# Context rows handed over transposed in a key and value projection

**Profile.** How to read it: one execution, slowest core, us unless ns; L and a number is a source line. 1 busy time by engine, 2 the same in 40 slices (tenths; PEclk the granted TensorE clock), 3 DMA queues, 4 the chain that set the end, 5 groups by cost and what they waited for, 6 DMA issues and landing times. The chain is left out here.

```text
span 2319.2 us, 36903 instructions
## 1 busy us (share of the span) xinstructions
PE 2215.4 (96%) x12966; PEld 1919.8 (83%) x12966; DVE 1169.4 (50%) x2420; ACT 1049.5 (45%) x2243; POOL 316.3 (14%) x379
## 2 busy tenths in 40 slices
PE   7999999999999997999999999898999999998789
PEld 6888888888888776999989889898998999876567
DVE  4211111111111276777767767676676777644654
ACT  4111111111111254676756757576676767743543
POOL 0000000000000012022040401304013040000100
PEclk9999999999999998999999999999999999999899
DMA  6212222221211484102020020200202000385242
GB/s 218 82 56 80 63 72 63 72 76 60 81 61 49 148 288 177 49 15 96 15 93 19 11 97 19 88 20 21 87 20 93 15 15 10 107 288 178 76 67 91
DMA packets 138125, 187.74 MB, mean 81 GB/s; under 512 B 23617, under 2 KB 103745, under 8 KB 135905
## 3 DMA queue, kind: packets, MB, share of 16 engines
q1 hardware_dynamic: 137952, 185.54, 24.0%
HBM read 132.04 MB, written 53.48 MB: 80 GB/s over the span
## 5 line engine op out<-in xcount | busy, mean ns | idle before, releaser
L1112 DVE TENSOR_TENSOR probsT_part<-psum,probsT_part 128x512 fp32r<-128x512 f32 x544 | 375.9, 691 | 310.7 <-ACT probsT_part L1040 309.8
L966 PE MATMUL psum<-probsT_part,values_part 128*128 128x256 f32 x3264 | 499.0, 289 | 9.3 <-DVE probsT_part L1112 9.3
L941 PE MATMUL psum<-keysT_part,queries 128*128 128x512 f32 (+1 forms) x1728 | 489.8, 408 | 13.2 <-issue 9.2
L966 PEld LDWEIGHTS psum<-probsT_part,values_part 128*128 128x128 f32 x3264 | 451.1, 190 | 51.3 <-DVE probsT_part L1112 15.1
L1040 ACT ACTIVATE probsT_part<-psum 128x512 fp32r<-128x512 f32 x544 | 325.1, 598 | 347.3 <-PE psum L953 347.3
L1032 ACT ACTIVATE scores<-scores,minus_max 128x512 f32<-128x512 f32 (+1 forms) x576 | 398.8, 693 | 0.0
L392 PE MATMUL psum<-wk_part,key_rowsT_part 128*128 128x512 f32 x1632 | 380.7, 392 | 2.1 <-DVE k_out L625 1.2
L392 PE MATMUL psum<-wv_part,key_rowsT_part 128*128 128x512 f32 x1632 | 376.9, 390 | 2.7 <-DVE wv_part L603 2.7
L1099 DVE TENSOR_SCALAR_CACHE_REDUCE scores<-psum 128x512 f32<-128x512 f32 (+1 forms) x576 | 364.7, 653 | 17.8 <-PE psum L941 17.8
L392 PEld LDWEIGHTS psum<-wv_part,key_rowsT_part 128*128 128x128 f32 x1632 | 305.9, 188 | 68.0 <-DVE wv_part L603 4.6
L392 PEld LDWEIGHTS psum<-wk_part,key_rowsT_part 128*128 128x128 f32 x1632 | 305.0, 189 | 64.8 <-issue 1.4
(11 more groups left out here) (159 smaller groups left out, 1693.9 us busy)
## 6 DMA issues: line engine op xcount, KB each, us to landing
k_scratch<-k_out SPq DMA_DIRECT2D x34, 512.0 KB, 2.9
v_scratch<-v_out SPq DMA_DIRECT2D x34, 512.0 KB, 3.2
k_raw<-k_scratch SPq DMA_DIRECT2D x8, 2176.0 KB, 9.3
v_raw<-v_scratch SPq DMA_DIRECT2D x8, 2176.0 KB, 13.7
key_rows<-in_ctx SPq DMA_DIRECT2D x32, 512.0 KB, 4.0
wo_raw<-in_Wo SPq DMA_DIRECT2D x16, 1024.0 KB, 7.0
w_raw<-in_Wq SPq DMA_DIRECT2D x20, 512.0 KB, 5.5
q_scratch<-q_part SPq DMA_DIRECT2D x16, 512.0 KB, 3.1
```

What stands on the lines that cost most here:

```text
L941: mm = eng.matmul(ps[:, S_BANK + n % 3, 0:width], queries[:, m, s, (n % 2) * P:(n % 2 + 1) * P], keysT[k][:, at:at + width], start=(i == 0 ...
L966: mm = eng.matmul(ps[:, O_BANK + m % 2, 0:ROWS], values[s][:, 2 * p + k, :], probsT[v][:, (m + p) % 2, k, :], start=(p == 0 and k == 0 and ...
L1112: eng.tensor_tensor(probsT[1][:, (m + p) % 2, :, :], ps[:, T_BANK + (m + p) % 2, :].rearrange("p (k r) -> p k r", r=ROWS), probsT[0][:, (m ...
```

**Starting point.**

- time, median of 3 executions: 2324.27 us (2323.96 to 2326.49)
- span of the profiled execution: 2319.2 us
- that execution: PE, DVE, ACT busy: 96%, 50%, 45% of the span
- 60 to 600 us: PE, DVE, ACT busy: 540.0, 94.3, 71.3 us
- granted TensorE clock, 60 to 600 us: 1.00
- granted TensorE clock, 900 to 960 us: 0.90
- load of a context tile: 512 KB, 4.0 us from issue to landing

**Reference program.**

```python
kv = jnp.concatenate([context, latents], axis=1)      # (1, 4096 + 256, 1024), float32
k = (kv @ Wk).reshape(bsz, kv_len, KV_HEADS, HEAD_DIM).transpose(0, 2, 1, 3)   # 8 heads of 128
v = (kv @ Wv).reshape(bsz, kv_len, KV_HEADS, HEAD_DIM).transpose(0, 2, 1, 3)
k = rms_norm(k, k_norm_w)
```

**Change tried.** The host hands the context over as tiles of 128 features x 128 rows, so that a loaded tile already has features on its partitions. TensorE's transposes of the 32 context tiles are gone, and so is their part in the waits: the splits of ScalarE and VectorE read the loaded buffer in place of PSUM, and a load waits for VectorE's split of the tile that had the buffer before. The two latent tiles are still transposed, with waits of their own. The wait for the identity matrix moves to the first of them.

```diff
--- before.py
+++ after.py
@@ -270,12 +270,11 @@
     with nc.Block() as block:
         @block.sync
         def _(eng):
-            ctx = a["ctx"].rearrange("b (t p) n -> p (b t) n", p=P)
             wq = a["Wq"].rearrange("(k p) n -> p k n", p=P)
 
             def load(i, par):
-                wait(eng, s_t, 2 * i + par - 1)
-                eng.dma_start(rows[:, par, :], ctx[:, bass.ds(2 * i + par, 1), :].rearrange("p o n -> p (o n)")).then_inc(s_rows[par], 16)
+                wait(eng, s_lo, 2 * i + par - 1)
+                eng.dma_start(rows[:, par, :], a["ctxT"][bass.ds(2 * i + par, 1), :, :].rearrange("o p n -> (o p) n")).then_inc(s_rows[par], 16)
 
             def load_weights(n):
                 wait(eng, s_wlo, n - 3)
@@ -370,13 +369,9 @@
 
         @block.tensor
         def _(eng):
-            def transposes(i, par, latent=False):
-                t = 2 * i + par
-                if latent:
-                    eng.wait_ge(s_ln, 7 + par)
-                else:
-                    wait(eng, s_rows[par], 16 * (i + 1))
-                wait(eng, s_lo, t)
+            def transposes(par):
+                eng.wait_ge(s_ln, 7 + par)
+                eng.wait_ge(s_lo, CTX_TILES + par)
                 for k in range(HID_TILES):
                     mm = eng.transpose(ps[:, T_BANK + k // 4, (k % 4) * P:(k % 4 + 1) * P],
                                        rows[:, par, k * P:(k + 1) * P], core.ident[:, :])
@@ -402,22 +397,16 @@
                 wait(eng, s_vrow, t)
                 product(V_BANK, par, wv_part, HID_TILES if first else None).then_inc(s_v, 1)
 
-            eng.wait_ge(s_const, 16)
-            transposes(0, 0)
-            transposes(0, 1)
             products(0, 0, first=True)
-            transposes(1, 0)
             products(0, 1)
             with eng.Fori(1, LAST) as i:
-                transposes(i, 1)
                 products(i, 0)
-                transposes(i + 1, 0)
                 products(i, 1)
-            transposes(LAST, 1)
             products(LAST, 0)
-            transposes(LATENT, 0, latent=True)
+            eng.wait_ge(s_const, 16)
+            transposes(0)
             products(LAST, 1)
-            transposes(LATENT, 1, latent=True)
+            transposes(1)
             products(LATENT, 0)
             products(LATENT, 1)
 
@@ -494,9 +483,14 @@
                 eng.activation(part[:, n % HID_TILES, :], w_buffer(n), ACT.Copy).then_inc(s_whi, 1)
 
             def high(i, par):
-                t = 2 * i + par
-                wait(eng, s_t, t + 1)
-                wait(eng, s_v, t - 1)
+                wait(eng, s_rows[par], 16 * (i + 1))
+                wait(eng, s_v, 2 * i + par - 1)
+                eng.activation(rowsT[0][:, par, :, :], rows[:, par, :].rearrange("p (k n) -> p k n", n=P),
+                               ACT.Copy).then_inc(s_hi, 1)
+
+            def high_latents(par):
+                eng.wait_ge(s_t, par + 1)
+                eng.wait_ge(s_v, CTX_TILES + par - 1)
                 eng.activation(rowsT[0][:, par, :, :],
                                ps[:, T_BANK:T_BANK + 2, :].rearrange("p b (k n) -> p (b k) n", n=P),
                                ACT.Copy).then_inc(s_hi, 1)
@@ -530,9 +524,9 @@
                 drain(i, 1)
                 high(i + 1, 1)
             drain(LAST, 0)
-            high(LATENT, 0)
+            high_latents(0)
             drain(LAST, 1)
-            high(LATENT, 1)
+            high_latents(1)
             drain(LATENT, 0)
             squares(s_k, KEY_TILES, K_BANK, KEY_TILES - 1)
 
@@ -605,6 +599,11 @@
 
             def low(i, par):
                 wait(eng, s_hi, 2 * i + par + 1)
+                eng.tensor_tensor(rowsT[1][:, par, :, :], rows[:, par, :].rearrange("p (k n) -> p k n", n=P),
+                                  rowsT[0][:, par, :, :].bitcast(F32), ALU.subtract).then_inc(s_lo, 1)
+
+            def low_latents(par):
+                eng.wait_ge(s_hi, CTX_TILES + par + 1)
                 eng.tensor_tensor(rowsT[1][:, par, :, :],
                                   ps[:, T_BANK:T_BANK + 2, :].rearrange("p b (k n) -> p (b k) n", n=P),
                                   rowsT[0][:, par, :, :].bitcast(F32), ALU.subtract).then_inc(s_lo, 1)
@@ -650,13 +649,12 @@
                 low(i + 1, 1)
             norm(LAST, 0)
             eng.wait_ge(s_rstd, ROW_TILES)
-            eng.wait_ge(s_t, CTX_TILES)
             for t in range(ROW_TILES):
                 eng.tensor_scalar(rows[:, t, :], core.x[:, t, :], mv[:, t, 0:1], mv[:, t, 3:4],
                                   ALU.subtract, ALU.mult).then_inc(s_ln, 1)
-            low(LATENT, 0)
+            low_latents(0)
             norm(LAST, 1)
-            low(LATENT, 1)
+            low_latents(1)
             norm(LATENT, 0)
             norm(LATENT, 1)
...
+def context_columns(ctx):
+
+    return ctx.reshape(CTX_TILES, P, HID_TILES, P).transpose(0, 3, 2, 1).reshape(CTX_TILES, P, HID)
...
+    given["ctxT"] = np.ascontiguousarray(context_columns(np.asarray(inputs["ctx_4096"])))
```

More of the change, by code:

```diff
@@ L2031 @@
 _NAMES = {
-    "x": "x", "ctx": "ctx_4096", "Wq": "L0_xattn_Wq", "Wk": "L0_xattn_Wk", "Wv": "L0_xattn_Wv",
+    "x": "x", "Wq": "L0_xattn_Wq", "Wk": "L0_xattn_Wk", "Wv": "L0_xattn_Wv",
     "Wo": "L0_xattn_Wo", "q_norm_w": "L0_xattn_q_norm_w", "k_norm_w": "L0_xattn_k_norm_w",
```

**Forecast.** The prediction took TensorE to set the pace in the key and value projection. From 2324.3 us it took 26.4 us for 29 transpose blocks and 0.6 us at the start, giving 2297.3 us, range 2293.5 to 2301.5 us.

**Effect.** Faster: a run takes 1.8% less time than it did.

| | before | after |
|---|---|---|
| time, median | 2324.11 us (2322.14 to 2326.49) | 2280.47 us (2276.18 to 2287.64) |
| ratio, 95% interval | | 0.9819 (0.9805 to 0.9833) |
| span of the profiled execution | 2319.2 us | 2274.4 us |

What follows compares the result with a forecast made beforehand.

Steps and rivals of the forecast that it cites:

- TensorE sets the pace of the projection and the transposes cost 0.91 us a tile: Key and value projection: TensorE busy all the time from 60 to 600 us; a tile falls from 22.67 to 21.76 us.
- 29 of the 32 blocks lie on the path, 26.4 us: Projection: transposes of tiles 0 to 2 are hidden by other waits; tiles 3 to 31 each save 0.91 us, 26.4 in all.
- The start gains 0.6 us: Kernel start: the first split no longer waits for transposes, so weight splits start up to 2 us earlier; counted as 0.6 us.
- The stretch without pauses could be granted a lower clock: Projection, 653 us without pauses: at clock 0.90 it takes 73 us more, kernel 2370 us; held unlikely, slower given 0.01.
- The sum: the time before, less what goes in the projection: Whole kernel: 2324.3 us less 26.4 for transposes and 0.6 at the start gives 2297.3 us; moved splits add nothing.

**Why the prediction was right in the stage and wrong in the sum.**

The changed kernel takes 2280.5 us against 2324.1, a gain of 43.6 us; 27.0 were forecast. The main cause of the surplus is that the change took 103 instructions out of TensorE's program and so moved the loop over the heads of the cross-attention, a later stage that was not edited, to another place in the 16 KB pieces in which the program is fetched. In both kernels TensorE stops for about 3 us at each of the five jumps back to the loop's start. Before, the start stood about 14 instructions ahead of a piece's end, and TensorE stopped again there, for 1.4 to 2.3 us, until it had the next piece; the change took this second stop away, and the five passes took 694.9 us in place of 709.4, 14.6 us less. With the 103 instructions put back as waits on a semaphore that is already set, and the transposes still gone, the second stop was back, the five passes took 709.0 us and the kernel 2296.1; with the transposes kept and the program moved by 153 such waits to the new place, the second stop was gone, and the kernel took 2304.5 us. The kernel before took 2321.9 us in the same comparison.

Point by point:

- *TensorE sets the pace of the projection and the transposes cost 0.91 us a tile.* Right. A tile of context takes 21.76 us without them, as forecast, and 22.67 with them.
- *29 of the 32 blocks lie on the path, 26.4 us.* Right. The projection ends 26.3 us earlier, 0.2 of them from the start, and the kernel with the program back at its old place is 2321.9 - 2296.1 = 25.8 us faster than the kernel before, though its waits make the projection end 2.2 us later.
- *The start gains 0.6 us.* Too much by 0.4 us, which hardly counts; what is left is the rest of two larger parts that nearly cancel. The key product of tile 1 starts at 40.68 us where it started at 42.45, 1.8 us earlier; but TensorE had no transposes to do while it waited, stood 2.84 us, and ran that product at a lower granted clock, so the value product behind it starts at 53.24 us against 53.45: 0.2 us are left. The timeline after, from the start:

```profile
40.68 12.72 PE L387 MATMUL psum<-wk_part,key_rowsT_part 128*128 128x512 f32 x48 [2.84 <-DVE k_out L624]
53.24 3.11 PE L387 MATMUL psum<-wv_part,key_rowsT_part 128*128 128x512 f32 x13
```

  Busy time and granted clock of that product, after (window in us, length, busy PE, PEld, DVE, ACT and POOL, then PEclk, DMA share, GB/s):

```profile
40.60:53.20 12.60, 12.52 (x48) 10.29 (x49) 1.06 (x1) 0.00 (x0) 0.00 (x0) 0.86 0.43 126
```

  The clock was 1.00 in the same product before, which took 53.45 - 42.45 = 11.00 us.
- *The stretch without pauses could be granted a lower clock.* It was not: 1.00 from 60 to 740 us, with 21.76 us for a tile of context.
- *The sum: the time before, less what goes in the projection.* This step failed. It took everything behind the projection as unchanged because its instructions are unchanged. Their addresses were not: 14.6 us went in the head loop alone. The trace before showed the cost that could move: 9.2 us of waits for "issue", that is, for no semaphore, in the middle of a group of matmuls, five times, once for each turn of the loop.

Where a turn's 2.9 us lie: 9.2 / 5 = 1.8 us are the second stop itself. The rest, 1.1 us, goes with the granted clock behind it. Busy time of TensorE and its clock in the 12 us from the end of a pass, at each of the five turns, before (window, length, busy PE, PEclk, DMA share, GB/s):

```profile
1190.00:1202.00 12.00, 6.98 (x31) 0.72 0.53 194
1331.80:1343.80 12.00, 7.57 (x35) 0.72 0.52 187
1472.80:1484.80 12.00, 6.40 (x29) 0.73 0.49 178
1615.20:1627.20 12.00, 6.76 (x29) 0.63 0.49 172
1758.20:1770.20 12.00, 7.40 (x33) 0.72 0.53 187
```

After, the same five turns:

```profile
1162.00:1174.00 12.00, 9.03 (x48) 0.86 0.53 194
1300.80:1312.80 12.00, 8.66 (x57) 1.00 0.50 187
1438.30:1450.30 12.00, 8.90 (x48) 0.86 0.53 187
1577.20:1589.20 12.00, 8.99 (x43) 0.72 0.53 187
1717.10:1729.10 12.00, 9.07 (x43) 0.72 0.52 193
```

If the clock is either 1.2 or 2.4 GHz at any moment, a mean of 0.72 is (1 - 0.72) / 0.5 x 12 = 6.7 us at the lower one; 0.86 is 3.4 us, and 1.00 none. The means of the five turns, 0.70 and 0.83, are 7.1 and 4.0 us by the same estimate. At the fifth turn both kernels had 0.72, and the pass behind it took 141.26 us before and 139.80 after: 1.5 us less, as much as its second stop of 1.42 us. Behind the second turn the clock rose from 0.72 to 1.00, and the pass took 140.95 and 137.54 us: 3.4 us less, with a second stop of 1.41. TensorE did nothing in the stops. With a second stop the clock behind it was 0.63 to 0.75 at all ten turns of the two kernels that have one at this place; without, it was 0.72 to 1.00 at the ten turns of the two kernels that have none. That the second stop holds the clock down is likely from this, but two turns with one stop stood at 0.72 too.

The Trainium skill, in "Runtime: NRT & Kernel Launch", section "Instruction fetch mechanics", says that a program is fetched in blocks of 16 KiB, or 256 instructions, that crossing a block's end costs little and is mostly hidden, and that a taken branch to a block which isn't held must fetch it first. The trace agrees on the block (97 pieces of 16 KB) and on the branch (about 3 us at each turn); on the crossing it differs where the branch's target lies a few instructions ahead of a block's end: that crossing cost 1.4 to 2.3 us.

Of the 1.7 us between the projection and the head loop's first turn, 1.5 lie in one product of the query projection, which took 12.55 us until the next group started at a granted clock of 0.87 before, and 11.06 us at 1.00 after. The place of the code does not explain it: with the transposes kept and the program moved by 153 waits, so that it stood as after the change, the same product had 0.87 again.

Open: what set the clock of that product, and the 2.2 us behind the head loop. Nor is it known why the executions of the changed kernel spread over 11.5 us, those of the kernel before over 4.4 us; the slowest of the changed kernel, 2287.64 us, had the lowest mean granted clock of its four, 0.979, where the fastest, 2276.18 us, had 0.984.

**What to carry to other kernels.**

Code that is added to or taken from an engine's program moves every loop behind it, and in this kernel a loop whose start lay just ahead of the end of a 16 KB piece paid for two fetches at each turn: 2.9 us a turn, in five turns 14.6 us, more than half of the 26.3 us that the edit itself was worth. Look among the waits for "issue" for one that comes once a turn, a few instructions behind the loop's start. Before crediting a gain or a loss to an edit, move the program by waits on a semaphore that is already set (some 100 to 150 instructions here) and time it again; compare the edited stage by itself, too. In this kernel a loop's start needed an estimated 3.5 us of work ahead of a piece's end, since TensorE could go on in the next piece 2.9 to 3.5 us after the restart.

**What the runs showed of the hardware.**

- After a backward jump, the fetch of the next 16 KB piece of TensorE's program started only 0.5 to 0.6 us after the jump's target had started to run, wherever the piece's end lay (at all five turns with about 14 and with about 117 instructions ahead of it), and took 1.0 to 1.5 us; TensorE went on 1.3 to 1.4 us after the fetch's end, 2.9 to 3.5 us after the restart, at five turns of the kernel before. So the stop was 1.4 to 2.3 us with about 14 instructions ahead of the piece's end, at most 0.91 us with about 25, and wasn't seen with about 117.
- The length of a stop alone does not tell the clock behind it. With the transposes kept and the program moved by 153 instructions of waits on a semaphore that is already set, the granted clock stayed at 1.00 behind the four turns with stops of 2.6 to 2.7 us, and was 0.86 behind the one of 3.0 us; the five passes took 686.3 us against 694.9 in the changed kernel. But in the changed kernel it was 1.00 behind the longest stop, 3.3 us, and 0.72 behind the shortest, 2.9 us. The first three turns of the kernel that was moved by 153 (window, length, busy PE, PEclk, DMA share, GB/s):

```profile
1194.00:1206.00 12.00, 9.39 (x62) 1.00 0.56 204
1330.80:1342.80 12.00, 8.99 (x48) 0.86 0.54 200
1469.60:1481.60 12.00, 9.34 (x61) 1.00 0.53 198
```

  Why its stops were shorter, and what else sets the clock, is open.
- Waits that are already satisfied are not free: 103 instructions of them ahead of the changed kernel's first matmul, which had started at 9.50 us, made it start at 12.28 us and the projection end 2.2 us later. Whether the waits themselves or the fetch of their instructions cost this was not separated.
